# First attention: value and sum rows alternate in one 32-column weight block

## The diff under test

A weight block of 32 columns now alternates a value and a one, so that one matmul gives weighted values in every other row of PSUM and sums in the rows between, for one kind of head pair in one half of the bank and with the order swapped in the other half. ScalarE copies the whole bank to SBUF, four transfers within SBUF of 64 rows x 1 KB put sums and values on matching rows, ScalarE takes the reciprocal later in the same turn, and GpSimd multiplies one turn later, so that output projection and addition work on tile n - 5. The rows of the output weight are laid out to fit. The bank of a bias row and the place of two small GpSimd operations change with the longer drain.

```diff
+DEPTH0 = 6
...
-EARLY_F, EARLY_G, EARLY_R = 28, 26, 26
+EARLY_F, EARLY_G, EARLY_R = 27, 26, 26
...
-        v_bd = z.sb("v_bd", [P, 2, 2, HALF0 + 2 * HD0])
-        ones = z.sb("ones", [P, 2, VW0])
-        rcp = z.sb("rcp", [P, D])
+        v_bd = z.sb("v_bd", [P, 2, 2 * HALF0 + 2])
+        mixed = z.sb("mixed", [P, 2, D])
+        sums, parts_o = z.sb("sums", [P, 2, D]), z.sb("parts_o", [P, 2, D])
...
+            def untangle(f, u):
+                sp.wait_ge(a_mixed, f + 1)
+                for dst, other, done in ((sums, 1, a_sums), (parts_o, 0, a_parts)):
+                    for half in range(2):
+                        here = half ^ other
+                        sp.dma_start(dst[half:P:2, u, :], mixed[here:P:2, half, :]).then_inc(done, 16)
...
+                if t >= 4:
+                    untangle(t - 4, t % 2)
...
+                    untangle(2 * i + u - 4, u)
                     values(2 * i + u, i, u)
+            for f in range(NT - 4, NT):
+                untangle(f, f % 2)
...
-            pool.memset(v_bd[:, :, :, :], 0.0).then_inc(a_fill, 1)
-            pool.memset(ones[:, :, :], 0.0).then_inc(a_fill, 1)
-            pool.wait_ge(a_fill, 3)
+            pool.memset(v_bd[:, :, :], 0.0).then_inc(a_fill, 1)
+            pool.wait_ge(a_fill, 2)
             for h in range(2):
                 for f in range(2):
-                    first = 2 * HD0 * f + HD0 * h
-                    pool.memset(ones[64 * h:64 * h + 64, f, first:first + HD0], 1.0).then_inc(a_fill, 1)
+                    ones = v_bd[64 * h:64 * h + 64, :, f * HALF0:(f + 1) * HALF0].rearrange("p u (m w) -> p u m w", w=VW0)
+                    first = 2 * HD0 * h + 1 - f
+                    pool.memset(ones[:, :, :, first:first + 2 * HD0 - 1:2], 1.0).then_inc(a_fill, 1)
...
+                if on[5]:
+                    pool.wait_ge(a_rcp, g + 1)
+                    pool.wait_ge(a_parts, 32 * g + 32)
+                    if later(g, 2):
+                        pool.wait_ge(a_out, g - 1)
+                    pool.tensor_tensor(att_t[:, v, :, :].rearrange("p c q -> p (c q)"), parts_o[:, v, :], sums[:, v, :],
+                                       ALU.mult).then_inc(a_att, 1)
...
-            both_halves = v_bd[:, :, :, :].rearrange("p u f w -> p u (f w)")
-
             def values(w, v, e):
                 pe.wait_ge(a_exp, 4 * w + e + 1)
                 if e == 0:
                     pe.wait_ge(a_vbd, 2 * w + 2)
                     if later(w, 1):
-                        pe.wait_ge(a_att, w)
+                        pe.wait_ge(a_mixed, w)
                 c, f = e // 2, e % 2
                 for b in range(2):
                     for j in range(4):
                         hp = 8 * (j // 2) + 2 * e + j % 2
-                        first = (b * NHP0 // 2 + 2 * (hp // 4) + hp % 2) * VW0
-                        pe.matmul(b_o[32 * j:32 * j + 32, c * P + b * S:c * P + (b + 1) * S],
-                                  both_halves[:, v, f * HALF0 + first:f * HALF0 + first + VW0], pr_t[:, e, j, b * S:(b + 1) * S],
-                                  start=(e == 0 and b == 0), stop=False)
-                for j in range(4):
-                    m = pe.matmul(b_o[32 * j:32 * j + 32, D + c * P:D + (c + 1) * P], ones[:, f, :], pr_t[:, e, j, :],
-                                  start=False, stop=(e == 3))
+                        first = f * HALF0 + (b * NHP0 // 2 + 2 * (hp // 4) + hp % 2) * VW0
+                        m = pe.matmul(b_o[32 * j:32 * j + 32, f * D + c * P + b * S:f * D + c * P + (b + 1) * S],
+                                      v_bd[:, v, first:first + VW0], pr_t[:, e, j, b * S:(b + 1) * S], start=True, stop=True)
                 return m
...
-                if on[4]:
-                    pe.wait_ge(a_att, f + 1)
+                if on[5]:
+                    pe.wait_ge(a_att, g + 1)
                     if on[0]:
                         pe.wait_ge(a_xnTc, t + 1)
-                    if later(f, 1):
-                        pe.wait_ge(a_x1, f)
+                    if later(g, 1):
+                        pe.wait_ge(a_x1, g)
                     for c in range(KC):
-                        m = pe.matmul(b_turn[:, D:2 * D], att_t[:, u, c, :], wo[:, c, :], start=(c == 0), stop=(c == KC - 1))
+                        m = pe.matmul(b_turn[:, D:2 * D], att_t[:, v, c, :], wo[:, c, :], start=(c == 0), stop=(c == KC - 1))
                     m.then_inc(a_out, 1)
...
                 if on[4]:
                     act.wait_ge(a_pv, f + 1)
                     if later(f, 1):
-                        act.wait_ge(a_att, f)
-                    act.activation(rcp[:, :], b_o[:, D:2 * D], ACT.Ln).then_inc(a_lnsum, 1)
-                    act.wait_ge(a_lnsum, f + 1)
-                    act.activation(rcp[:, :], rcp[:, :], ACT.Exp, scale=-1.0).then_inc(a_rcp, 1)
+                        act.wait_ge(a_sums, 32 * f)
+                        act.wait_ge(a_parts, 32 * f)
+                    if later(f, 2):
+                        act.wait_ge(a_att, f - 1)
+                    act.activation(mixed[:, :, :].rearrange("p f q -> p (f q)"), b_o[:, :], ACT.Copy).then_inc(a_mixed, 1)
                 if on[3]:
                     exps(0)
                 if on[0]:
@@ -461,10 +475,17 @@
                         act.wait_ge(a_pv, a - 1)
                     for h in range(2):
                         rows = slice(64 * h, 64 * h + 64)
-                        act.activation(v_bd[rows, u, :, 0:HALF0].rearrange("p f (m w) -> p f m w", w=VW0)[:, :, :, h * HD0:(h + 1) * HD0],
+                        blocks = v_bd[rows, u, :].rearrange("p (f w) -> p f w", f=2)[:, :, 0:HALF0].rearrange("p f (m w) -> p f m w", w=VW0)
+                        act.activation(blocks[:, :, :, 2 * HD0 * h:2 * HD0 * (h + 1) - 1:2],
                                        b_qk[rows, 0:D].rearrange("p (f m d) -> p f m d", f=2, d=HD0), ACT.Copy).then_inc(a_vbd, 1)
                 if on[3]:
                     exps(2)
+                if on[4]:
+                    act.wait_ge(a_sums, 32 * f + 32)
+                    act.activation(sums[:, u, :], sums[:, u, :], ACT.Ln).then_inc(a_lnsum, 1)
+                    act.wait_ge(a_lnsum, f + 1)
+                    act.activation(sums[:, u, :], sums[:, u, :], ACT.Exp, scale=-1.0).then_inc(a_rcp, 1)
+                if on[3]:
                     exps(3)
...
-                if on[4]:
-                    dve.wait_ge(a_rcp, f + 1)
-                    if later(f, 2):
-                        dve.wait_ge(a_out, f - 1)
-                    dve.tensor_tensor(att_t[:, u, :, :].rearrange("p c q -> p (c q)"), b_o[:, 0:D], rcp[:, :],
-                                      ALU.mult).then_inc(a_att, 1)
                 if on[2]:
                     sc = b_s[:, :].rearrange("p (h s) -> p h s", s=S)
                     dve.wait_ge(a_s, a + 1)
@@ -530,13 +544,12 @@
                         dve.wait_ge(a_prT, 4 * a - 4)
                     dve.tensor_tensor(sub[:, u, :].rearrange("p (h s) -> p h s", s=S), sc, stretch(top[:, :], S),
                                       ALU.subtract).then_inc(a_sub, 1)
-                if on[4]:
-                    dve.wait_ge(a_out, f + 1)
-                    dve.wait_ge(a_bias, f + 1)
-                    dve.tensor_tensor(tile_of(k.xres, f), b_turn[:, D:2 * D], tile_of(k.xres, f), ALU.add).then_inc(a_x1, 1)
-                if on[4]:
-                    dve.wait_ge(a_x1, f + 1)
-                    dve.bn_stats(tile_of(k.raw, f), tile_of(k.xres, f)).then_inc(a_raw1, 1)
+                if on[5]:
+                    dve.wait_ge(a_out, g + 1)
+                    dve.wait_ge(a_bias, g + 1)
+                    dve.tensor_tensor(tile_of(k.xres, g), b_turn[:, D:2 * D], tile_of(k.xres, g), ALU.add).then_inc(a_x1, 1)
+                    dve.wait_ge(a_x1, g + 1)
+                    dve.bn_stats(tile_of(k.raw, g), tile_of(k.xres, g)).then_inc(a_raw1, 1)
...
-        def gpsimd(pool):
+        def prepare(pool):
             pool.memset(pick[:, :, :, :], 0.0).then_inc(f_fill, 1)
 
             pool.wait_ge(k.loaded, 16 * len(k.later_loads))
             pool.tensor_tensor(k.vb_col[:, :], k.vb_cols[:, 0:KC], k.vb_cols[:, KC:2 * KC], ALU.add).then_inc(k.g_vbcol, 1)
+
+        def gpsimd(pool):
...
-                        pe.wait_ge(k.g_obias, 1)
+                        pe.wait_ge(k.a_x1, NT)
...
+            turns(pool, a_step, NT, DEPTH0)
+            turn(a_step, NT, DEPTH0, NT)
+            turn(a_step, NT, DEPTH0, NT + 1)
+            f_prepare(pool)
+            for n in range(NT + 2, NT + 5):
+                turn(a_step, NT, DEPTH0, n)
             f.gpsimd(pool)
...
+            turn(a_step, NT, DEPTH0, NT + 3)
             f_step(1, 0, 1, [True, True, False, False], ranked=True)
+            turn(a_step, NT, DEPTH0, NT + 4)
 
             pe.wait_ge(k.g_vbcol, 1)
-            pe.wait_ge(k.a_x1, NT)
             for c in range(KC):
```

(72 more changed lines are left out.)

## The computation

```python
q = (x @ Wq).reshape(b, n, N_HEADS, HEAD_DIM)
k, v = jnp.split(ctx @ Wkv, 2, axis=-1)
...
q = apply_axial_rope(q, pos_map)
k = apply_axial_rope(k, ctx_pos_map)
scale = 1.0 / np.sqrt(HEAD_DIM).astype(np.float32)
logits = jnp.einsum('bqhd,bkhd->bhqk', q, k) * scale
w = jax.nn.softmax(logits, axis=-1)
attn = jnp.einsum('bhqk,bkhd->bqhd', w, v)
attn = attn.reshape(b, n, N_HEADS * HEAD_DIM)
return attn @ Wout + bout
```

## The kernel as it stood

| | |
|---|---|
| median of 3 runs | 958.96 us (952.14 to 959.59) |
| the profiled execution, span | 953.2 us |
| busy: PE, PEld | 835.0 us (88%), 631.8 us |
| busy: DVE, ACT, POOL | 654.7 us (69%), 446.5 us, 336.1 us |

### Its profile

How to read it: one execution, slowest core, us unless ns; L and a number is a source line. 1 busy time by engine, 2 the same in 40 slices (tenths; PEclk the granted TensorE clock), 3 DMA queues, 4 the chain that set the end, 5 groups by cost and what they waited for, 6 DMA issues and landing times. The chain is left out here.

```text
span 953.2 us, 27954 instructions
## 1 busy us (share of the span) xinstructions
PE 835.0 (88%) x10344; PEld 631.8 (66%) x10344; DVE 654.7 (69%) x1594; ACT 446.5 (47%) x1053; POOL 336.1 (35%) x295
## 2 busy tenths in 40 slices
PE   3899999999998899999889999999998870488883
PEld 2577777777776798988656666666666760255552
DVE  5888888888887566555377777777776478346561
ACT  2355555555555333233456666666666660023230
POOL 3444444444441050000134334444432010457763
PEclk8799999999999999999999999999999885599997
DMA  7431000000007000000001111111110199455543
GB/s 233 130 73 30 11 17 17 16 11 17 17 11 228 1 13 0 0 0 0 3 18 30 33 30 27 30 33 33 33 33 26 38 349 292 129 145 92 90 67 33
DMA packets 62365, 56.91 MB, mean 60 GB/s; under 512 B 24176, under 2 KB 57328, under 8 KB 62320
## 3 DMA queue, kind: packets, MB, share of 16 engines
q1 hardware_dynamic: 56176, 46.88, 16.8%
q0 software_dynamic: 6144, 9.44, 5.8%
HBM read 42.07 MB, written 14.22 MB: 59 GB/s over the span
## 5 line engine op out<-in xcount | busy, mean ns | idle before, releaser
L433 ACT ACTIVATE pr_t<-bank 128x512 f32<-128x512 f32 x128 | 76.5, 598 | 86.3 <-PE bank L323 85.5
L864 POOL TENSOR_TENSOR g_k_bd<-g_k_t,head_mask 128x1024 f32<-128x1024 f32 x32 | 60.6, 1895 | 123.9 <-ACT g_k_t L1043 123.9
L323 PE MATMUL bank<-ident,sub 128*128 128x128 f32 x512 | 82.7, 284 | 2.9 <-ACT pr_t L433 1.8
L285 POOL TENSOR_TENSOR rot<-part_a,part_b 128x512 f32<-128x512 f32 x32 | 42.7, 1334 | 112.5 <-DVE part_b L549 112.5
L323 PEld LDWEIGHTS bank<-ident,sub 128*128 128x128 f32 x512 | 56.3, 141 | 32.2 <-issue 17.8
L688 ACT ACTIVATE f_hid<-bank,b 128x128 f32<-128x128 f32 x128 | 36.6, 368 | 86.6 <-PE bank L634 86.6
L293 POOL TENSOR_TENSOR k_bd<-qk_t,head_mask 128x1024 f32<-128x1024 f32 x32 | 60.7, 1896 | 45.0 <-ACT qk_t L455 45.0
L531 DVE TENSOR_TENSOR sub<-bank,top 128x2048 f32<-128x2048 f32 x32 | 73.3, 2292 | 3.9
L859 POOL TENSOR_TENSOR xres<-xres,g_out_bias 128x256 f32 (+1 forms) x32 | 23.4, 731 | 143.7 <-DVE g_xn L1067 143.7
L527 DVE TENSOR_REDUCE top<-bank 128x32 f32<-128x2048 f32 x32 | 73.0, 2282 | 1.4 <-PE bank L311 1.4
L634 PE MATMUL bank<-f_xs_t,w 128*128 128x128 f32 x512 | 63.8, 278 | 0.0
(11 more groups left out here) (219 smaller groups left out, 2054.1 us busy)
## 6 DMA issues: line engine op xcount, KB each, us to landing
table<-r_row SPq DMA_DIRECT2D x16, 320.0 KB, 8.5
e_first_gu<-in_experts_in SPq DMA_DIRECT2D x6, 768.0 KB, 7.4
out<-xres SPq DMA_DIRECT2D x32, 128.0 KB, 1.7
e_w_gu<-in_experts_in SPq DMA_DIRECT2D x5, 768.0 KB, 8.5
xres<-in_x SPq DMA_DIRECT2D x2, 1152.0 KB, 10.7
e_first_d<-in_experts_out SPq DMA_DIRECT2D x6, 384.0 KB, 8.8
xres<-in_experts_in SPq DMA_DIRECT2D x3, 768.0 KB, 12.1
keys_in<-in_ctx_t SPq DMA_DIRECT2D x32, 64.0 KB, 1.9
```

Source lines behind the costliest of these rows:

```text
L285: pool.tensor_tensor(rot[:, v, :], part_a[:, v, :], part_b[:, v, :], ALU.add).then_inc(a_rot, 1)
L323: m = pe.transpose(b_pr[:, j * P:(j + 1) * P], sub[:, v, cols], k.ident[:, :])
L433: act.activation(pr_t[:, e, :, :].rearrange("p j q -> p (j q)"), b_pr[:, :], ACT.Exp).then_inc(a_exp, 1)
L864: pool.tensor_tensor(k_bd[:, v, :, :, :, :].rearrange("p c b h s -> p (c b) h s"), k_t[:, v, :, :].rearrange("p c (b a s) -> p (c b) a s", ...
```

## Expected

The prediction took the first attention to be bound by TensorE's order of work. From 959 us it took 18 us for the shorter turns and added 4 us for the longer pipeline's end: 945 us, range 934 to 959.

## On the chip

Run time went down by 1.6%.

The kernel after takes 938.12 us (median of 4 runs, 934.99 to 944.39) against 957.93 us for the kernel before beside it (4 runs, 952.14 to 959.59): ratio 0.984, 95% interval 0.98 to 0.9881. By the ratio that is 0.016 x 957.93 = 15.3 us less.

A forecast was written before the change was run, and what follows sets the result against it.

The forecast's parts named there:

- TensorE's order of work: First attention: claimed to be what bounds it, with TensorE busy 220.30 of 222.00 us and one turn taking 8.8 us.
- The saving of a turn: First attention, each turn: four ones blocks hold 0.88 us, some 0.6 us comes back, 18 us in about 30 turns.
- The longer drain: End of the first attention: the pipeline, a turn longer, was to cost 3 to 4 us.
- the last tile has nothing to hide behind: Last tile of the longer pipeline: nothing was to hide its copy, transfers and reciprocal, costing 3 to 4 us.
- The transfers: Four per turn: at 1.9 us per landing, sums there about 4 us into the turn, before ScalarE asks for them.
- The rival case: Late transfers make ScalarE wait about 1 us every turn, giving 975 us; slower by over 1% had chance 0.14.

## Looking back

### Why the prediction was right in its sum and off in two terms

**The main cause.** The kernel after took 938.12 us against 957.93 us, ratio 0.984. In the first attention TensorE's order of work sets the turn, and the change takes 1024 matmuls with ones out of it. With those matmuls put back as idle work, and all else of the change left in, the kernel took 952.34 us, 0.9976 of the kernel before (0.9934 to 1.0018), and its turns in the loop, each from one block of score matmuls to the next, were 8.80 to 8.83 us, as before the change. Without them they are 8.25 and 8.53 us in alternation. The first matmul with the feed-forward part's weights starts at 322.0 us before, at 321.6 us with the ones put back and at 307.1 us after: 14.5 of the 14.9 us are the ones, 0.4 us all the rest together. That the multiply went from VectorE to GpSimd is worth some 2 to 3 us: with it back on VectorE the last score block of the first attention came 2.2 us later, and the kernel took 940.59 us. The reverse test, the kernel before with three of four ones blocks left out and the other engines' work kept, had turns of 8.48 and 8.54 us and reached its last score block 9.5 us earlier. Its total stayed at 954.21 us: nine of its ten runs had a lower mean clock (0.938 to 0.944), and in the traced one the routing took 103.2 us instead of 94.5.

**The saving of a turn: right in mechanism, too large in size.** The prediction put it at 0.6 us, not the 0.88 us that the four blocks hold, because the last value block waits for the fourth exponential. In the trace after that block does wait for it, 0.27 us a turn, and starts 0.05 us behind its end; the shorter turn is 8.25 us, 0.55 us less. What the prediction missed is the end of the loop, which it put at nothing. Every second turn, where TensorE goes back to the loop's start, is 0.28 us longer; before, the difference was 0.03 us. The loop's own branch stands in that gap. These are its records on TensorE's sequencer in the first attention, in the kernel before, in the kernel after and with four turns in the loop's body (count; shortest, median and longest in ns; first and last start in us):

```profile
L80 PEldq COMPARE_BRANCH  x13: 76/208/251, 78.0 to 289.6; - x13
```

```profile
L81 PEldq COMPARE_BRANCH  x13: 76/208/247, 74.8 to 276.3; - x13
```

```profile
L145 PEldq COMPARE_BRANCH  x6: 76/208/234, 107.6 to 274.2; - x6
```

The branch takes some 208 ns where it goes back, and 76 ns at the last pass, at 276.3 us in the kernel after, where the turn is 8.28 us instead of 8.53. It costs the same before and after; what changed is what runs beside it. In the kernel before one starts at 166.2 us, while a turn's last eight ones matmuls are still to run, from 166.32 us until the next score block at 166.68 us:

```profile
L80 PEldq COMPARE_BRANCH  x1: 208/208/208, 166.2 to 166.2; - x1
```

```profile
166.32 0.40 PE L343 MATMUL bank<-pr_t,ones 128*32 128x128 f32 x8
```

In the kernel after one starts at 158.8 us, as soon as the turn's last weight load is issued; the loop's register work follows, and the score block starts only at 159.27 us:

```profile
L81 PEldq COMPARE_BRANCH  x1: 208/208/208, 158.8 to 158.8; - x1
```

With the ones put back as idle work the gap was gone, and with four turns in the loop's body only every fourth turn was longer. The Trainium skill, page "Runtime: NRT & Kernel Launch", section "Instruction fetch mechanics", says that a taken branch out of the fetched window stalls until its target is fetched. The trace after speaks against such a fetch here: it has no packet of instructions between 75 and 283 us, where these gaps stand. So the mean saving in the loop was 8.81 - 8.39 = 0.42 us. Over all turns the last score block moved from 297.8 us (first fence, before) to 283.8 us (second, after), 14.0 us instead of the predicted 18; with the ones put back it came at 296.5 us, so 12.7 us of that are the ones, and 1.3 us came in the first turns, while the pipeline fills.

```profile
297.79 1.08 PE L311 MATMUL bank<-k_bd,qk_t 32*64 32x256 f32 x20
299.47 0.68 PE L311 MATMUL bank<-k_bd,qk_t 32*64 32x256 f32 x12 [0.60 <-issue]
```

```profile
283.79 1.12 PE L330 MATMUL bank<-k_bd,qk_t 32*64 32x256 f32 x32
```

**The longer drain: predicted to cost 3 to 4 us, cost about 1.** From the last score block to the first matmul with the feed-forward part's weights it took 322.0 - 297.8 = 24.2 us before and 307.1 - 283.8 = 23.3 us after. But in this stretch, too, ones are gone: two tiles are still to come there, eight blocks of 0.22 us. With the ones put back as idle work it took 321.6 - 296.5 = 25.1 us, 0.9 us more than before. Such differences hold to about 1 us: the last score block before has a gap of 0.60 us in its middle (last line of the first fence above), and with four turns in the loop's body the same stretch took 21.9 us. The bare latency is there: for the last tile ScalarE waits 3.34 us for the transferred sums, as its timeline after shows.

```profile
300.96 0.42 ACT L485 ACTIVATE sums<-sums 128x256 f32<-128x256 f32 x1 [3.34 <-DMA sums<-mixed]
```

But the drain before had a hole of that size already. There VectorE came to the multiply of the last tile only behind feed-forward work, and TensorE stood 3.75 us for it (first fence, before); after, TensorE stands 2.50 us at the same projection, and only after it has done the selection matmuls (L673) of the feed-forward part, which the change puts ahead of that projection (second fence). The prediction's premise that the last tile has nothing to hide behind did not hold.

```profile
317.27 1.14 PE L389 MATMUL bank<-wo,att_t 128*128 128x256 f32 x4 [3.75 <-DVE att_t L522]
```

```profile
299.29 1.11 PE L673 MATMUL bank<-f_pick,f_xn 128*128 128x64 f32 x8 [1.10 <-DVE f_pick L742]
...
303.12 2.07 PE L402 MATMUL bank<-wo,att_t 128*128 128x256 f32 x4 [2.50 <-POOL att_t L303]
```

**The sum.** Predicted were 18 - 4 = 14 us less, 945 us; the traces show 14.9 us less at the start of the feed-forward part's weights, and the ratio of 0.984 makes 15.3 us. Instead of 18 us the ones gave 14.5, and instead of costing 4 us all the rest gave 0.4. That the two errors cancelled was luck. The median of 938.12 us lies 7 us under the forecast, as the medians are 19.8 us apart. Scatter from the routing, which took 94.5 us in one trace and 103.3 us in the other, would explain that; the clocks of the four runs of the kernel before are not on record, so it is not shown. The 19 later runs of the kernel before had a median of 953.58 us, 15.5 us above the kernel after.

**The transfers: right.** Each lands in the 1.9 us of an ordinary 64 KB load, and in the loop no wait of ScalarE for them appears. The rival case, 975 us by a wait of 1 us in every turn, did not come up.

### What to carry to other kernels

When an engine is busy throughout, price a block by how far the next instruction on that engine moves when it goes, and look for the dependency that then holds its successor: here 0.88 us of matmuls gave 0.55 us. A wait close to a loop's end exposes the branch back to its start, 0.28 us in each pass here, which longer work had covered: keep enough issued work on the engine at that place, or put more turns into the body. A longer pipeline need not cost its full latency at the end, where the old end had a hole of its own or other work can go into the wait; read the last turns of the trace before as closely as one in the middle.

### What the runs showed of the hardware

VectorE's multiply of 128x256 with both inputs in SBUF took 0.41 us at its shortest, but 1.50 us as a rule when placed beside GpSimd's sum of 1.29 us, ending 0.29 us after it. The same multiply with one input in PSUM took 0.42 to 0.43 us in all 32 turns of the kernel before, at 158.86 us, for one, beside an addition of 0.72 us on GpSimd from 158.88 us. The Trainium skill, page "SBUF — State Buffer", section "SBUF: two separate sides", says that a VectorE operation with two SBUF inputs and a GpSimd operation that reads SBUF exclude each other for a whole instruction; this trace agrees, by the 1.50 us.

The branch at the end of a loop took TensorE's sequencer 208 ns at the median and 76 ns at the last pass; in the same trace VectorE's took 56 ns and ScalarE's 45 ns at the median.

Removing work in the first attention can be hidden in the total by a later stretch: the routing took 94.5 us in the trace of the kernel before, and 103.3 us in that of the kernel after, where the granted clock was 0.50 while TensorE was busy for ten of ten us. The expert stretch behind it gave 3.7 us of that back.
